# Sensitivity weights of 11 half tiles computed beside the first graph product, stored to DRAM and fetched back

## What was changed

Eleven more half tiles get their weights during product 1: eight of pass 0 (tiles 16 to 23) and three of pass 1 (10, 11, 12). The result of each is stored from ScalarE's queue to a DRAM tensor and fetched in pass 3 or 2 in place of the adjacency tile. 43 half tiles are left for passes 2 and 3. The orders of the passes, of message steps, of front steps of group 2 and of GpSimd's gathers are re-placed, and the blocks' results (`results_store`) are stored from ScalarE's queue instead of SyncE's.

```diff
-    ORDER = [list(range(T)), [], [], list(range(T))]
-    for i in range(KEEP):
-        ORDER[1] += [HT + i, i]
-    ORDER[1] += list(range(HT + KEEP, T)) + [10, 11, 12] + LATE
-    ORDER[2] = list(range(KEEP)) + LATE + [10, 11, 12] + list(range(HT, T))
+    SAVED = [list(range(HT, HT + 8)), [10, 11, 12]]
+    own0 = list(range(8, HT)) + list(range(T - 8, T))
+    own3 = list(range(HT)) + list(range(T - 8, T))
+    ORDER = [list(range(8)), [], [], []]
+    for i in range(8):
+        ORDER[0] += [SAVED[0][i], own0[2 * i], own0[2 * i + 1]]
+        ORDER[3] += [SAVED[0][i], own3[3 * i], own3[3 * i + 1], own3[3 * i + 2]]
+    for i, t in enumerate(SAVED[1] + list(range(KEEP))):
+        ORDER[1] += [t, HT + i]
+    ORDER[1] += list(range(HT + 13, T)) + LATE
+    ORDER[2] = list(range(HT)) + list(range(HT, T))
...
+    EARLY = sorted(list(stored_by.values()) + kept[:KEEP])
+    NE = len(EARLY)
+    SENS = EARLY + [u for u in range(2 * T + KEEP, 4 * T) if not fetched[u]]
...  SyncE, load_unit
+                if fetched[u]:
+                    w = stored_by[HALF[p], t]
+                    sp.wait_ge(saved[slot_of[w]], 16 * saves_of[w])
+                    sp.dma_start(slots[s][:, :], stored_at(w)).then_inc(loaded[s], 16)
+                    return
...  SyncE, experts (results_store is gone from it)
             def experts(g):
-                bias_load(g, 0)
-                bias_load(g, 1)
                 for b in range(NBLK):
-                    if b + 2 < NBLK:
-                        bias_load(g, b + 2)
-                    if b >= 2:
-                        results_store(g, b - 2)
-                for b in range(NBLK - 2, NBLK):
-                    results_store(g, b)
+                    bias_load(g, b)
...  VectorE, passes 0 and 1
-                if r >= 9 and r % 2 and (r - 9) // 2 < KEEP:
-                    mask((r - 9) // 2)
-                if r >= 11 and r % 2 and (r - 11) // 2 < KEEP:
-                    squared((r - 11) // 2)
+                if u >= 12 and u - 4 in EARLY:
+                    k = EARLY.index(u - 4)
+                    mask(k)
+                    if k:
+                        squared(k - 1)
...  VectorE, product 2 (i counts units from the start of pass 2)
-                if k == 47:
-                    choose(2)
-                if k == 49:
-                    place(2)
+                while i < SENS[k] - 2 * T - 1:
+                    i += 1
+                    if i in (14, 17, 21, 24):
+                        combine_first(1, (14, 17, 21, 24).index(i))
...
+                    if i == 46:
+                        choose(2)
+                    if i == 48:
+                        place(2)
...  ScalarE, passes 0 and 1
+                if u in EARLY:
+                    k = EARLY.index(u)
+                    invert(k)
+                    if k >= 2:
+                        store_sensitivity(k - 2)
+                    if k:
+                        sensitivity(k - 1)
...  ScalarE, experts
                     extra(g, i)
+                    if i:
+                        results_store(g, i - 1)
+                results_store(g, NBLK - 1)
```

More of the change, by code:

```diff
@@ L33, in gnn_moe_two_layers @@
     HALF = (0, 1, 1, 0)
+    SAVED = [list(range(HT, HT + 8)), [10, 11, 12]]
     LATE = [13, 14, 15]
-    ORDER = [list(range(T)), [], [], list(range(T))]
-    for i in range(KEEP):
-        ORDER[1] += [HT + i, i]
-    ORDER[1] += list(range(HT + KEEP, T)) + [10, 11, 12] + LATE
-    ORDER[2] = list(range(KEEP)) + LATE + [10, 11, 12] + list(range(HT, T))
+    own0 = list(range(8, HT)) + list(range(T - 8, T))
[8 more added lines that the diff above has]
+    ORDER[2] = list(range(HT)) + list(range(HT, T))
     UNITS = [(p, t) for p in range(4) for t in ORDER[p]]
-    kept = [u for u, (p, t) in enumerate(UNITS) if p == 1 and t in ORDER[2][:KEEP + len(LATE)]]
-    kept.sort(key=lambda u: ORDER[2].index(UNITS[u][1]))
+    kept = [T + ORDER[1].index(t) for t in list(range(KEEP)) + LATE]
     NK = len(kept)
+    kept_at = {2 * T + t: T + ORDER[1].index(t) for t in list(range(KEEP)) + LATE}
+    stored_by = {(HALF[p], t): p * T + ORDER[p].index(t) for p in (0, 1) for t in SAVED[p]}
+    fetched = [p >= 2 and (HALF[p], t) in stored_by for p, t in UNITS]
+    EARLY = sorted(list(stored_by.values()) + kept[:KEEP])
+    NE = len(EARLY)
+    SENS = EARLY + [u for u in range(2 * T + KEEP, 4 * T) if not fetched[u]]
     WEIGHTS = "weights"
-    slot_of, before_of, loads_of = [], [], []
+    slot_of, before_of, loads_of, saves_of = [], [], [], {}
     free = [(s, None) for s in range(NS)]
-    loads = [0] * NS
+    storing = []
+    loads, saves = [0] * NS, [0] * NS
     w_slot = []
@@ L53, in gnn_moe_two_layers @@
             free.append((w_slot[0][0], WEIGHTS))
-        if p == 2 and u - 2 * T < NK:
-            s = slot_of[kept[u - 2 * T]]
+        if u in kept_at:
+            s = slot_of[kept_at[u]]
             before_of.append(None)
         else:
+            while storing and storing[0] + 7 <= u:
+                w = storing.pop(0)
+                free.append((slot_of[w], w))
             s, b = free.pop(0)
@@ L62, in gnn_moe_two_layers @@
         loads_of.append(loads[s])
-        if u not in kept:
+        if u in stored_by.values():
+            saves[s] += 1
+            saves_of[u] = saves[s]
+            storing.append(u)
+        elif u not in kept:
             free.append((s, u))
@@ L67, in gnn_moe_two_layers @@
     diag_no = [sum(has_diagonal[:u]) for u in range(len(UNITS))]
-    SENS = kept[:KEEP] + list(range(2 * T + KEEP, 4 * T))
     ctx = ExitStack()
@@ L156, in gnn_moe_two_layers @@
         ys_d = [nc.dram_tensor(f"ys_d{i}", (NBLK * SL, D), F32, kind="Internal").ap() for i in range(2)]
+        sens_d = nc.dram_tensor("sens_d", (len(stored_by) * P, HW), F32, kind="Internal").ap()
         W1d, W2d, b2d = [w1a, w1b], [w2a, w2b], [b2a, b2b]
@@ L165, in gnn_moe_two_layers @@
         loaded = [sem(f"loaded{s}") for s in range(NS)]
+        saved = [sem(f"saved{s}") for s in range(NS)]
         consts = sem("consts")
@@ L233, in gnn_moe_two_layers, with stored_at @@
         COMB = {0: 2, 1: 3}
+        def stored_at(u):
+            k = list(stored_by.values()).index(u)
+            return sens_d[k * P:(k + 1) * P, :]
         def batch(kind, q):
@@ L296, in load_unit @@
                     sp.wait_ge(down_done, 2 * NBLK)
+                elif before_of[u] in saves_of:
+                    sp.wait_ge(saved[s], 16 * saves_of[before_of[u]])
                 elif before_of[u] is not None:
                     sp.wait_ge(prod, before_of[u] + 1)
+                if fetched[u]:
[3 more added lines that the diff above has]
+                    return
                 sp.dma_start(slots[s][:, :], adj_t[t * P:(t + 1) * P, HALF[p] * HW:(HALF[p] + 1) * HW]).then_inc(loaded[s], 16)
@@ L317, in bias_load, with fill @@
                              b2d[g // 2][bass.ds(v, 1), :].to_broadcast([P, D])).then_inc(b2_in[n % NB], 16)
[L319 to L325, removed]
+            def fill(i):
+                v = xs_d[i].rearrange("(p s) d -> p (s d)", p=P)
+                z = hT[1][:, :, :].rearrange("p c d -> p (c d)")
+                w = NBLK * SL // BK * BK
+                sp.dma_start(v[:, 0:w].rearrange("p (c d) -> p c d", d=BK),
+                             z.unsqueeze(1).to_broadcast([P, w // BK, BK])).then_inc(filled, 16)
+                sp.dma_start(v[:, w:NBLK * SL], z[:, 0:NBLK * SL - w]).then_inc(filled, 16)
             def experts(g):
-                bias_load(g, 0)
-                bias_load(g, 1)
                 for b in range(NBLK):
-                    if b + 2 < NBLK:
-                        bias_load(g, b + 2)
-                    if b >= 2:
-                        results_store(g, b - 2)
-                for b in range(NBLK - 2, NBLK):
-                    results_store(g, b)
+                    bias_load(g, b)
             def store(g, q):
@@ L359, in _ @@
                 load_unit(u)
[L360 to L366, removed]
+                if u in (T + 6, T + 18):
+                    fill((u - T - 6) // 12)
             load_weights(0)
@@ L369, in _ @@
             experts(1)
-            for u in range(2 * T + NK, 4 * T):
-                load_unit(u)
+            for u in range(2 * T + KEEP, 4 * T):
+                if u not in kept_at:
+                    load_unit(u)
             load_weights(1)
@@ L429, in send_rows @@
                 if g < 2:
-                    pool.wait_ge(filled, 16 * 4)
+                    pool.wait_ge(filled, 32 * (g + 1))
                 for k in range(2):
@@ L436, in send_rows, with fetch_results @@
                             oob_is_err=False).then_inc(x_sent, 16)
-            def fetch_results(g, q):
+            def fetch_results(g, q, part=(0, 1)):
                 n = 4 * g + q
-                if q == 0:
+                if q == 0 and 0 in part:
                     pool.wait_ge(rows_mm, NQ * (g - g % 2 + 2))
```

(142 more changed lines are left out.)

## The computation

```python
def sensitivity(r, mu, sigma):                      # second layer's weights, mu 1, sigma 0.5
    return jnp.exp(-(1.0 / r - 1.0 / mu) ** 2 / (2.0 * sigma * sigma))

h = layernorm(x)
x = x + (1 / (adj.sum(1) + beta))[:, None] * (adj @ h + beta[:, None] * h) @ kernel + bias   # graph product 1
x = x + moe_gelu(layernorm(x))                      # 8 experts, top 2, hidden 256
msg = layernorm(x) @ W + B
x = x + jnp.where(adj < 1.0, sensitivity(adj), 0.0) @ msg                                    # graph product 2
x = x + moe_relu(layernorm(x))
```

## Where the time went without the edit

| what | before |
|---|---|
| median of 3 runs | 953.45 us |
| profiled execution | 948.14 us |
| its span | 946.4 us |
| TensorE matmul busy | 728.1 us (77%) |
| VectorE busy | 523.2 us (55%) |
| ScalarE busy | 496.4 us (52%) |
| GpSimd busy | 380.7 us (40%) |
| adjacency loads | 115 of 1024 KB |

### One profiled run, no edit

One profiled execution on the slowest core, in us unless ns is written; L12 is line 12 of the kernel. 1 busy time (PEld: TensorE's weight loads), 2 busy tenths in 40 slices (PEclk: granted clock), 3 DMA queues, 4 the chain that ended last, 5 costly groups with the idle time before them and its releaser, 6 DMA issues.

```text
span 946.4 us, 10042 instructions
## 1 busy us (share of the span) xinstructions
PE 728.1 (77%) x2720; PEld 425.4 (45%) x2720; DVE 523.2 (55%) x1050; ACT 496.4 (52%) x481; POOL 380.7 (40%) x311
## 2 busy tenths in 40 slices
PE   6899999999888258999387868786777798449800
PEld 2344455444687257844133323442322487338600
DVE  5300043947455026769689779998977265115411
ACT  0000013567655124599758999999899544113300
POOL 3100010488115774484860001211688013775375
PEclk9999999999999769999789998899799899859955
DMA  9699997469455448689444755456511054538622
GB/s 358 261 423 423 417 421 282 164 204 340 155 143 169 139 131 227 197 298 328 151 156 155 249 185 177 163 168 205 180 35 36 29 162 152 173 97 236 215 75 74
DMA packets 85079, 192.89 MB, mean 204 GB/s; under 512 B 13603, under 2 KB 61474, under 8 KB 70050
## 3 DMA queue, kind: packets, MB, share of 16 engines
q1 hardware_dynamic: 63586, 163.40, 49.2%
q0 software_dynamic: 8192, 16.79, 5.6%
q10 hardware_dynamic: 13248, 12.06, 4.3%
HBM read 163.63 MB, written 28.57 MB: 203 GB/s over the span
## 4 chain that ended last, share of the span: by engine, by line
PE 33%; ACT 17%; POOL 17%; issue 14%; DVE 12%; DMA 3%; SPq 2%; POOLq 1%; ACTq 0%; DVEq 0%
PE bank L1089 21%; POOL AG L449 11%; ACT slot L961 6%; ACT slot L963 5%; POOL xs_d L433 5%; ACT slot L968 5%; PE bank L1192 4%; DVE slot L538 3%; PE bank L1204 3%; DVE slot L543 3%; SPq L357 2%; PE bank L1173 1%; PE bank L1140 1%; POOL rs L392 1%; DMA w1x<-in_w1b 1%
## 5 line engine op out<-in xcount | busy, mean ns | idle before, releaser
L1089 PE MATMUL bank<-slot,XS 128*128 128x512 f32 x1024 | 481.1, 626 | 67.4 <-ACT slot L968 42.5
L1089 PEld LDWEIGHTS bank<-slot,XS 128*128 128x128 f32 x1024 | 200.2, 200 | 323.9 <-issue 246.9
L433 POOL DMA_INDIRECT xs_d<-XNR,sli x128 | 167.8, 1311 | 67.6 <-issue 50.1
L392 POOL TENSOR_TENSOR rs<-ve,nhalf 128x4 f32<-128x4 f32 (+1 forms) x29 | 41.7, 1438 | 355.8 <-DVE ve L494 355.8
L449 POOL DMA_INDIRECT AG<-ys_d,sli x128 | 156.8, 1225 | 57.6 <-issue 37.7
L543 DVE SCALAR_TENSOR_TENSOR slot<-slot 128x2048 f32<-128x2048 f32 x64 | 146.5, 2289 | 39.0 <-ACT slot L963 39.0
L961 ACT ACTIVATE slot<-slot,tiny 128x2048 f32<-128x2048 f32 x64 | 127.5, 1992 | 54.2 <-DVE slot L538 54.2
L982 ACT ACTIVATE hT<-bank,b1s 128x256 f32<-128x256 f32 x184 | 77.2, 471 | 148.7 <-PE bank L1192 148.7
L538 DVE SCALAR_TENSOR_TENSOR slot<-slot 128x2048 f32<-128x2048 f32 x64 | 146.1, 2283 | 0.0
L968 ACT ACTIVATE slot<-slot,minus 128x2048 f32<-128x2048 f32 x64 | 127.2, 1987 | 2.0 <-DVE slot L543 2.0
L963 ACT ACTIVATE slot<-slot 128x2048 f32<-128x2048 f32 x64 | 122.3, 1911 | 2.0
(11 more groups left out here) (102 smaller groups left out, 355.9 us busy)
## 6 DMA issues: line engine op xcount, KB each, us to landing
slot<-in_adj_t SPq DMA_DIRECT2D x115, 1024.0 KB, 5.5
xb<-xs_d ACTq DMA_DIRECT2D x92, 128.0 KB, 3.4
ys_d<-yb SPq DMA_DIRECT2D x92, 128.0 KB
w1x<-in_w1a SPq DMA_DIRECT2D x46, 128.0 KB, 3.5
w1x<-in_w1b SPq DMA_DIRECT2D x46, 128.0 KB, 3.1
xs_d<-hT SPq DMA_DIRECT2D x2, 2816.0 KB, 25.4
b2x<-in_b2a SPq DMA_DIRECT2D x46, 64.0 KB, 4.0
b2x<-in_b2b SPq DMA_DIRECT2D x46, 64.0 KB, 3.6
```

Of the source, the lines that this page charges most:

```text
L433: pool.indirect_dma_start(out=xs_d[g % 2], out_offset=bass.IndirectOffsetOnAxis(ap=sli[g][:, k, j:j + 1], axis=0), in_=XNR[:, j, :], in_of ...
L1089: ins = nc.tensor.matmul(bank[:, 4 * (p % 2) + b, :], XS[:, t, :], slots[s][:, b * BK:(b + 1) * BK], start=i == 0, stop=i == T - 1)
```

## Expected

Product 2 was taken as bound by ScalarE, with TensorE setting the pace in passes 0 and 1. 953.5 - 65 + 2 + 8 + 12 - 2 = 908 us, less another 6 gives 902, range 884 to 926.

## Timing with the edit

Change in run time: -2.4%.

The changed kernel takes 930.5 us, the median of four runs (928.8 to 931.9), against 953.6 us for the kernel before (951.7 to 954.6). The ratio is 0.976, 95% interval 0.974 to 0.978: faster by 23 us, where 51 were forecast, and the time lies outside the stated range.

A forecast was written before the change was run, and what follows sets the result against it.

The forecast's parts named there:

- What carried it: Product 2, bound by ScalarE at 5.89 us per half tile: taking out 11 of 54 half tiles saves 65 us.
- The further 6 us hoped for: Product 2: re-placed message steps may give back some of ScalarE's early idle time, another 6 us.
- the loss at the start of pass 1: Product 1: VectorE's masks and squares, 2.3 us each, stand between graph rows TensorE waits for; estimated cost 8 us.
- slow case: Stores and masks starve TensorE in product 1 by 30 us or more, late send, held-up queue: 965 us; chance of slower 0.04.
- Two us for eight added stores in pass 0: Pass 0: 8 added 1 MB stores on busy DMA engines cost 2 us, as TensorE had a lead of loaded tiles.
- Twelve us for the late send of group 2's rows: End of product 2: the send ends after the weights, costing 12 us of wait before experts group 2.
- The blocks' results stored from ScalarE's queue, put at minus 2 us: Experts: storing results from ScalarE's queue, with expert weights loaded further ahead, saves 2 us.

## Looking back

### Why the prediction was wrong

The kernel was forecast at 902 us and takes 930.5.

**What carried it: right.** Product 2, in which a half tile goes through two steps on VectorE (mask, square) and three on ScalarE (Ln, Exp, Exp), its weights, was said to be bound by ScalarE, and taking 11 of 54 half tiles out of it to save 65 us. The stage went from 349.2 to 286.1 us, 63.1 us less (282.5 to 287.5 in seven traces of kernels with the same steps in this stage), and ScalarE's busy time in it from 313.2 to 250.9, 62.3 us less. The further 6 us hoped for from re-placed message steps did not come: ScalarE's idle time there was 36.0 us and is 35.2.

**The step that failed: the loss at the start of pass 1, put at 8 us and measured at 38.1.** In the first 12 units of pass 1 (a unit is the product of one half tile) stands the front of experts group 0: graph rows, normalising, turning rows into columns, logits. TensorE, VectorE and ScalarE hand these to one another between the units. The prediction saw that masks and squares of 2.3 us would stand between the graph rows that TensorE waits for, but charged them as a small piece of VectorE's time, with nothing for what a mask itself waits for, nothing for ScalarE and nothing for TensorE's clock. It should have walked one turn of the loop: TensorE ends a product, VectorE masks that very half tile and squares the one before it (4.5 us), does a diagonal (a small step on a tile just loaded), then the sum of the graph rows, and only then does TensorE go on; ScalarE's Ln and two Exps (5.9 us) stand likewise ahead of its normalising and column steps. These element-wise steps become serial with TensorE, not beside it, and again at the turns and logits. The stretch from the first graph rows to unit 12 took 46.7 us before and takes 84.8 in the changed kernel: TensorE stands still 25.3 us in it, and its matmuls take 12.8 us longer at a granted clock of 0.82 instead of 1.00. With the same steps placed two units later in both engines' order, so that they no longer wait for the product just begun, the stretch took 58.9 us and the kernel 0.950 of the time of the kernel before, against 0.976 for the changed kernel. With the steps left in place but done on 8 of 2048 columns the stretch took 68.7 us. With the stores cut to a sixteenth of their bytes, a rival cause, it stayed at 84.6 us. The prediction's slow case had the loss at 30 us or more, by stores and masks together; it came by the masks' place, not by the stores. **The main cause of the measured outcome is thus 63 us won in product 2, less 38 us lost beside the front of group 0, of which 26 us hang on where the weights' steps stand in the fixed order of VectorE and ScalarE.**

**A second cause, hidden behind the first.** The fill of the gathered rows' buffer (2.8 MB, from SyncE's queue) was put among the tile loads of the same stretch, and one tile lands 13.4 us after its issue. In the changed kernel VectorE reaches that tile's diagonal only 1.1 us before it lands. With the steps moved alone, TensorE stood 9.4 us at it; with the fill moved six loads later as well, 0.85 us, the stretch took 51.2 us and the kernel 0.941 of the time before; with only the fill moved, the ratio was 0.976 as without it. With the fill in place and the stores cut to a sixteenth VectorE did not wait for the tile either, which points to stores and fill together. The prediction had no term for the fill. The last 4.5 us (51.2 - 46.7) are 2.3 us of stops and 2.2 us of slower matmuls.

**Two us for eight added stores in pass 0: no loss is seen.** The first graph rows came at 127.0 us instead of 128.1, and between 127.5 and 130.4 in the traces of the other kernels, in which pass 0 is the same or has smaller stores.

**Twelve us for the late send of group 2's rows: wrong, they cost nothing.** GpSimd sends these rows near the end of product 2, and the experts behind it need them. The send was read from stretches of 20 us as 75 us ending at 737, with 3 us of slack before ScalarE's end. Instruction by instruction it began at 668.5 and ended at 732.7 us, 64 us, and its end must be held against TensorE's last product at 747.9 (ScalarE's last weights end at 743.2): 15 us of slack. In the changed kernel it ends at 725.6 and TensorE at 726.9; the slack was used up, not overrun, and the gap from there to the first expert matmul is 4.9 us in both. That these 12 us were charged and did not come is luck: they made the forecast look less wrong than its step at pass 1 was.

**The blocks' results stored from ScalarE's queue, put at minus 2 us: no gain, and perhaps a loss.** Experts 0 and 1 grew from 154.4 to 159.5 us. With the stores and the weights' loads back in their old place on SyncE's queue they took 155.3 us, against 157.2 to 159.5 in six traces without that, and the ratio of the kernel was 0.971 against 0.976. That points to a loss of 2 to 4 us, but the intervals touch, so it is not shown. By the Trainium skill, "Trainium Kernel Development and Optimization", Key Constraints, DMAs from the Sync, Scalar and GpSimd queues run on the same 16 DMA engines and a second issuing engine saves only the issue time; the runs agree in this, that the move to ScalarE's queue brought no time; the store's issue there takes 0.33 us.

### What to carry to other kernels

Idle share says that an engine has time for more work, not where in its order the work may stand: before putting a step there, walk one turn of the loop and see whether it waits for an instruction that has only just been issued on the engine that will wait for it. If it does, placing it later can give most of the loss back: two units later gave 25.8 of 38.1 us here, with all the work kept. And after removing a stall look again at the same place: a late transfer can hide behind it. Mending it was worth nothing here before the stall was gone (ratio 0.976 either way) and 0.9% after (0.950 to 0.941).

### What the runs showed of the hardware

A stall of TensorE can cost more than its own length. In the changed kernel the product of one half tile took 3.60 us while TensorE ran without stops, and also after a stop of 1.8 us, but 4.65, 5.68 and 6.36 us after stops of 7.3, 6.7 and 4.6 us. The granted clock of those stretches was 0.64 to 0.84 in the mean, a mix of the levels of 2.4 and 1.2 GHz:

```profile
150.00:160.00 10.00, 9.84 (x32) 4.70 (x30) 4.00 (x2) 3.25 (x5) 0.92 (x1) 1.00 1.01 424
160.00:170.00 10.00, 3.49 (x14) 3.00 (x15) 3.44 (x18) 8.54 (x13) 1.01 (x1) 0.64 0.91 380
170.00:180.00 10.00, 5.40 (x15) 2.54 (x13) 4.86 (x4) 2.97 (x2) 0.00 (x0) 0.84 0.33 117
180.00:190.00 10.00, 10.00 (x30) 5.71 (x31) 0.19 (x1) 4.28 (x4) 0.00 (x0) 0.67 0.36 116
```

In the front stretch that was 12.8 us on top of 25.3 us of standing still, half as much again. By the Trainium skill, "TensorE: Matmul & The Clock Gate", Part 1, the clock gate lets through 1.2 GHz when the array is idle or cold and 2.4 GHz when it is busy; the trace agrees, with the half tile's product slow right behind the long stops and at 3.68 us again for the next one, which ran without a stop.
